# Quantised tiles turned by DMA transposes instead of TensorE

## What was changed

The quantised gate and up halves of tiles 2 to 13 are written as 16-bit numbers to `q`, and one DMA transpose of 128x1024 elements on SyncE's queue turns them into `q_turned`; inter tiles 0 to 11 go the same way through `qi` and `qi_turned` (128x256 elements). The products read the turned copies directly. TensorE still turns gate and up of tiles 0, 1, 14 and 15 (`EDGE_TILES`) and inter tiles 12 to 15, with their evictions on ScalarE. The integers are now carried as multiples of 2^-24 (`UNIT`). Gate and up have lag 4 and come first in TensorE's slot, the addition of x and the store lag 7; down alternates between two banks.

```diff
-LAG = dict(mix=0, y=0, xs=1, amax=2, scale=2, quant=2, turn=3, qT=3, gate_up=3, gate=4, silu=4, siluw=4, up=4,
-           inter=4, xi=4, amax_i=5, scale_i=5, quant_i=5, turn_i=6, qiT=6, down=6, res=6)
+UNIT = 2.0**-24
+ROUND_MAGIC = (1.5 * 2.0**23 + float(0x6600)) * UNIT
+LAG = dict(mix=0, y=0, xs=1, amax=2, scale=2, quant=2, turn=2, turn_by_tensor=3, gate_up=4, gate=4, silu=4, siluw=4, up=4,
+           inter=4, xi=4, amax_i=5, scale_i=5, quant_i=5, turn_i=5, down=6, res=7)
...
+    BY_TENSOR = LAST - 3
+    EDGE_TILES = (0, 1, LAST - 1, LAST)
...
+    Q_BUFS, TURN_BUFS = 2, 3
...
         def down_bank(c):
+            if c < BY_TENSOR:
+                return bank[:, 6 + c % 2, :]
...
-            for c in range(T - 1):
-                wait_tile(sp, res_done, c)
-                sp.dma_start(out_tiles[c], res[:, c % RES_BUFS, :]).then_inc(out_stored[c % RES_BUFS], 16)
+            for s in range(LAG["turn"], T - 1 + LAG["res"]):
+                c = s - LAG["turn"]
+                if c < T and c not in EDGE_TILES:
+                    wait_tile(sp, qu_done, c)
+                    wait_tile(sp, gu_done, c - TURN_BUFS)
+                    sp.dma_start_transpose(q_turned[:, c % TURN_BUFS],
+                                           q[:, c % Q_BUFS].rearrange("p n h -> p (n h)")).then_inc(q_turned_in[c % TURN_BUFS], 16)
+                c = s - LAG["turn_i"]
+                if 0 <= c < BY_TENSOR:
+                    wait_tile(sp, qi_done, c)
+                    wait_tile(sp, down_done, c - TURN_BUFS)
+                    sp.dma_start_transpose(qi_turned[:, c % TURN_BUFS], qi[:, c % Q_BUFS, :]).then_inc(inter_turned[c % TURN_BUFS], 16)
+                if has(s, "res"):
+                    c = s - LAG["res"]
+                    wait_tile(sp, res_done, c)
+                    sp.dma_start(out_tiles[c], res[:, c % RES_BUFS, :]).then_inc(out_stored[c % RES_BUFS], 16)
...
             def quantise(c, half, done):
-                nc.scalar.activation(xs[:, c % XS_BUFS, half, :], xs[:, c % XS_BUFS, half, :], ACT.Copy, bias=ROUND_MAGIC,
-                                     scale=gu_scale(rscales, c, half)).then_inc(done, 1)
+                if c in EDGE_TILES:
+                    nc.scalar.activation(xs[:, c % XS_BUFS, half, :], xs[:, c % XS_BUFS, half, :], ACT.Copy, bias=ROUND_MAGIC,
+                                         scale=gu_scale(rscales, c, half)).then_inc(done, 1)
+                else:
+                    wait_q_turned(act, c - Q_BUFS)
+                    nc.scalar.activation(q[:, c % Q_BUFS, half, :], xs[:, c % XS_BUFS, half, :], ACT.Copy,
+                                         scale=gu_scale(rscales, c, half)).then_inc(done, 1)
...
             def quantise_inter(c):
                 rscales_ready(act, c + SCALE_I_SLOT)
-                nc.scalar.activation(xi[:, c % XI_BUFS, :], xi[:, c % XI_BUFS, :], ACT.Copy, bias=ROUND_MAGIC,
-                                     scale=inter_scale(rscales, c)).then_inc(qi_done, 1)
+                if c < BY_TENSOR:
+                    wait_turned(act, c - Q_BUFS)
+                    nc.scalar.activation(qi[:, c % Q_BUFS, :], xi[:, c % XI_BUFS, :], ACT.Copy,
+                                         scale=inter_scale(rscales, c)).then_inc(qi_done, 1)
+                else:
+                    nc.scalar.activation(xi[:, c % XI_BUFS, :], xi[:, c % XI_BUFS, :], ACT.Copy, bias=ROUND_MAGIC,
+                                         scale=inter_scale(rscales, c)).then_inc(qi_done, 1)
 
...
             for s in range(3, DRAIN):
                 if has(s, "silu"):
                     silu(s - LAG["silu"])
-                if has(s, "qiT"):
-                    evict_qiT(s - LAG["qiT"])
-                if has(s, "qT") and s > LAG["qT"]:
-                    c = s - LAG["qT"]
-                    wait_tile(act, tr_done, c)
-                    wait_tile(act, gu_done, c - 2)
-                    nc.scalar.activation(qT[:, c % 2].rearrange("p c n -> p (c n)"), tr_ps[c % 2], ACT.Copy,
-                                         bias=-HALF_OFFSET).then_inc(qT_done, 1)
+                c = s - LAG["turn_by_tensor"]
+                if c in EDGE_TILES[1:-1]:
+                    wait_tile(act, tr_done, edge(c))
+                    nc.scalar.activation(qT[:, edge(c) % 2].rearrange("p c n -> p (c n)"), tr_ps[c % 2], ACT.Copy,
+                                         scale=UNIT, bias=-HALF_OFFSET * UNIT).then_inc(qT_done, 1)
...
             def down(c, between=None):
-                wait_tile(pe, qiT_done, c)
+                if c < BY_TENSOR:
+                    wait_turned(pe, c)
+                    turned_c = qi_turned[:, c % TURN_BUFS]
+                else:
+                    pe.wait_ge(qiT_done, c - BY_TENSOR + 1)
+                    turned_c = qiT[:, c % 2]
                 if c == 0:
                     pe.wait_ge(wd_split, PARTS - 1)
-                if c < LAST - 2:
+                if c < BY_TENSOR:
+                    wait_tile(pe, res_done, c - 2)
...
+                if c in EDGE_TILES:
+                    wait_tile(pe, qT_done, edge(c))
+                    turned_c = qT[:, edge(c) % 2]
+                else:
+                    wait_q_turned(pe, c)
+                    turned_c = q_turned[:, c % TURN_BUFS]
...
             def steps(parts):
                 for s in range(AHEAD, DRAIN):
-                    if has(s, "turn"):
-                        turn_tile(s - LAG["turn"])
-                    if has(s, "turn_i"):
-                        turn_inter(s - LAG["turn_i"])
+                    if has(s, "gate_up"):
+                        gate_up(s - LAG["gate_up"], parts)
+                    if s - LAG["turn_by_tensor"] in EDGE_TILES[:-1]:
+                        turn_tile(s - LAG["turn_by_tensor"])
                     if has(s, "mix") and s > AHEAD:
                         mix_tile(s)
                     if has(s, "down"):
                         down(s - LAG["down"])
-                    if has(s, "gate_up"):
-                        gate_up(s - LAG["gate_up"], parts)
+                gate_up(LAST - 1, parts)
```

More of the change, by code:

```diff
@@ L22 @@
 HALF_OFFSET = 1536.0
-ROUND_MAGIC = 1.5 * 2.0**23 + float(0x6600)
-LAG = dict(mix=0, y=0, xs=1, amax=2, scale=2, quant=2, turn=3, qT=3, gate_up=3, gate=4, silu=4, siluw=4, up=4,
-           inter=4, xi=4, amax_i=5, scale_i=5, quant_i=5, turn_i=6, qiT=6, down=6, res=6)
+UNIT = 2.0**-24
+ROUND_MAGIC = (1.5 * 2.0**23 + float(0x6600)) * UNIT
+LAG = dict(mix=0, y=0, xs=1, amax=2, scale=2, quant=2, turn=2, turn_by_tensor=3, gate_up=4, gate=4, silu=4, siluw=4, up=4,
+           inter=4, xi=4, amax_i=5, scale_i=5, quant_i=5, turn_i=5, down=6, res=7)
 SCALE_I_SLOT = LAG["scale_i"] - LAG["scale"]
@@ L119, in adaln_ffn_kernel @@
         xs = sb("xs", [P, XS_BUFS, 2, H])
+        q = sb("q", [P, Q_BUFS, 2, H], FP16)
+        q_turned = sb("q_turned", [P, TURN_BUFS, 2 * HC, P], FP16)
         qT = sb("qT", [P, 2, 2 * HC, P], BF16)
@@ L123, in adaln_ffn_kernel @@
         xi = sb("xi", [P, XI_BUFS, I])
+        qi = sb("qi", [P, Q_BUFS, I], FP16)
+        qi_turned = sb("qi_turned", [P, TURN_BUFS, IC, P], FP16)
         qiT = sb("qiT", [P, 2, IC, P], BF16)
@@ L214, in adaln_ffn_kernel @@
         qi_done = sem("qi_done")
+        q_turned_in = [sem(f"q_turned_in_{b}") for b in range(TURN_BUFS)]
+        inter_turned = [sem(f"inter_turned_{b}") for b in range(TURN_BUFS)]
         tri_done = sem("tri_done")
@@ L229, in wait_tile, with wait_turned, wait_q_turned, edge @@
                 eng.wait_ge(s, c + 1)
+        def wait_turned(eng, c):
+            if c >= 0:
+                eng.wait_ge(inter_turned[c % TURN_BUFS], 16 * (c // TURN_BUFS + 1))
+        def wait_q_turned(eng, c):
+            if c >= 0 and c not in EDGE_TILES:
+                eng.wait_ge(q_turned_in[c % TURN_BUFS], 16 * len([t for t in range(c % TURN_BUFS, c + 1, TURN_BUFS) if t not in EDGE_TILES]))
+        def edge(c):
+            return EDGE_TILES.index(c)
         def has(s, stage):
@@ L343, in smooth_inter @@
                 wait_tile(pool, inter_done, c)
-                wait_tile(pool, tri_done, c - XI_BUFS)
+                if c - XI_BUFS < BY_TENSOR:
+                    wait_tile(pool, qi_done, c - XI_BUFS)
                 nc.gpsimd.tensor_tensor(xi[:, c % XI_BUFS, :], inter[:, c % 2, :], inv_i, ALU.mult).then_inc(xi_done, 1)
@@ L356, in _ @@
                     wait_tile(pool, y_done, c)
-                    wait_tile(pool, tr_done, c - XS_BUFS)
+                    if c - XS_BUFS in EDGE_TILES:
+                        wait_tile(pool, tr_done, edge(c - XS_BUFS))
+                    else:
+                        wait_tile(pool, qu_done, c - XS_BUFS)
                     nc.gpsimd.tensor_tensor(xs[:, c % XS_BUFS, 0:halves],
@@ L421, in evict_qiT @@
             def evict_qiT(c):
-                wait_tile(act, tri_done, c)
-                wait_tile(act, down_done, c - 2)
+                act.wait_ge(tri_done, c - BY_TENSOR + 1)
```

(54 more changed lines are left out.)

## What the kernel has to compute

```python
out = jnp.einsum('boi,bih->boh', agg_w, x) + agg_b[:, :, None]      # conditional mix
def _dynamic_quant(x, inv_smooth):
    xs = x.astype(jnp.float32) * inv_smooth
    scale = jnp.maximum(jnp.max(jnp.abs(xs), axis=-1, keepdims=True) / QMAX, 1e-08)
    q = jnp.clip(jnp.round(xs / scale), -QMAX, QMAX)
    return (q, scale)
qg, sg = _dynamic_quant(x_flat, inv_gate)                           # [2048, 512]
qu, su = _dynamic_quant(x_flat, inv_up)
gate_out = _quant_gemm(qg, sg, w_gate, s_wgate)                     # to [2048, 256]
up_out = _quant_gemm(qu, su, w_up, s_wup)
inter = jnp.clip(jax.nn.silu(gate_out) * up_out, -10, 10).astype(jnp.bfloat16)
qi, si = _dynamic_quant(inter, inv_inter)
return x + _quant_gemm(qi, si, w_down, s_wdown)                     # to [2048, 512]
```

## The kernel as it stood

| what | value |
|---|---|
| time, median of 3 runs | 93.77 us (93.65 to 94.73) |
| profiled execution, its own time | 93.76 us |
| its span in the profile | 92.0 us |
| PE busy | 77.9 us (85%) |
| DVE (VectorE) busy | 71.2 us (77%) |
| ACT (ScalarE) busy | 70.6 us (77%) |
| POOL (GpSimd) busy | 58.1 us (63%) |
| chain that ended last | PE 53%, DVE 21%, ACT 9% |
| mean granted TensorE clock | 0.992 |

### Its profile

How to read it: one execution, slowest core, us unless ns; L and a number is a source line. 1 busy time by engine, 2 the same in 40 slices (tenths; PEclk the granted TensorE clock), 3 DMA queues, 4 the chain that set the end, 5 groups by cost and what they waited for, 6 DMA issues and landing times.

```text
span 92.0 us, 1791 instructions
## 1 busy us (share of the span) xinstructions
PE 77.9 (85%) x578; PEld 38.5 (42%) x585; DVE 71.2 (77%) x160; ACT 70.6 (77%) x131; POOL 58.1 (63%) x55
## 2 busy tenths in 40 slices
PE   3998998665888899999999999999999779897820
PEld 1432820213343363635546362554636446442410
DVE  2079373639779879999998999999899999799840
ACT  6187067996999998998999899899989898833300
POOL 1000694497699896897989789798978983320000
PEclk9999999999999999999999999999999999999996
DMA  2999999999000003032030303203030320300372
GB/s 46 255 308 361 400 405 395 387 387 348 17 0 0 0 4 125 1 113 104 10 114 0 114 0 125 101 13 114 0 115 6 114 105 9 114 4 0 132 266 73
DMA packets 6490, 11.92 MB, mean 130 GB/s; under 512 B 752, under 2 KB 1264, under 8 KB 6480
## 3 DMA queue, kind: packets, MB, share of 16 engines
q1 hardware_dynamic: 6480, 11.79, 35.9%
HBM read 7.59 MB, written 4.19 MB: 128 GB/s over the span
## 4 chain that ended last, share of the span: by engine, by line
PE 53%; DVE 21%; ACT 9%; issue 7%; DMA 4%; POOL 2%; SPq 0%; DVEq 0%; POOLq 0%; ACTq 0%
PE bank L682 16%; PE bank L724 13%; PE bank L744 9%; PE bank L696 6%; DVE amax L578 5%; DMA mix<-mix_stack 4%; ACT xs L395 4%; PE bank L663 3%; PE bank L706 2%; ACT y L391 2%; DVE bank L492 2%; DVE mix L515 2%; DVE amax L487 2%; DVE glu L482 2%; PE bank L775 2%
## 5 line engine op out<-in xcount | busy, mean ns | idle before, releaser
L358 POOL TENSOR_TENSOR xs<-y,row_sb 128x1024 f32<-128x1024 bf16 (+1 forms) x16 | 33.9, 2122 | 2.5 <-ACT y L391 2.5
L724 PE MATMUL bank<-wd,qiT 128*128 128x512 bf16 x83 | 21.4, 388 | 2.5 <-ACT qiT L424 1.6
L395 ACT ACTIVATE xs<-xs,rscales 128x512 f32<-128x512 f32 x32 | 21.4, 723 | 1.6 <-DVE rscales L478 1.5
L682 PE MATMUL bank<-x_sb,blocks_all 32*32 32x512 f32 x128 | 18.3, 650 | 1.0 <-ACT y L391 0.6
L744 PE MATMUL bank<-wgu,qT 128*128 128x256 bf16 x128 | 17.2, 275 | 1.5 <-ACT qT L414 0.9
L578 DVE TENSOR_REDUCE amax<-xs 128x2 f32<-128x1024 f32 x15 | 18.2, 1213 | 0.3
L340 POOL TENSOR_TENSOR glu<-glu,row_sb 128x256 f32<-128x256 f32 x15 | 10.9, 728 | 9.1 <-ACT glu L419 7.7
L744 PEld LDWEIGHTS bank<-wgu,qT 128*128 128x128 bf16 x128 | 12.0, 96 | 8.5 <-ACT qT L441 2.1
L724 PEld LDWEIGHTS bank<-wd,qiT 128*128 128x128 bf16 x90 | 7.6, 96 | 18.2 <-ACT qiT L424 10.4
L441 ACT ACTIVATE qT<-bank 128x1024 bf16<-128x1024 f16 x14 | 14.2, 1016 | 0.4 <-PE bank L696 0.4
L696 PE MATMUL bank<-eyes,xs 128*128 128x128 f16 x128 | 10.8, 220 | 2.0 <-ACT xs L395 1.6
(11 more groups left out here) (66 smaller groups left out, 66.2 us busy)
## 6 DMA issues: line engine op xcount, KB each, us to landing
x_sb<-x SPq DMA_DIRECT2D x16, 256.0 KB, 9.0
out<-res SPq DMA_DIRECT2D x15, 256.0 KB, 2.1
wgu<-w_gate_up SPq DMA_DIRECT2D x2, 512.0 KB, 6.8
wd<-w_down SPq DMA_DIRECT2D x1, 512.0 KB, 4.9
row_sb<-rows SPq DMA_DIRECT2D x1, 512.0 KB, 6.8
mix<-mix_stack SPq DMA_DIRECT2D x1, 396.0 KB, 4.0
row_sb<-rows SPq DMA_DIRECT2D x1, 384.0 KB, 8.3
row_sb<-rows SPq DMA_DIRECT2D x1, 256.0 KB, 5.1
```

The costliest lines, as they stand in the source:

```text
L358: nc.gpsimd.tensor_tensor(xs[:, c % XS_BUFS, 0:halves], y[:, c % Y_BUFS, :].unsqueeze(1).broadcast_to((P, halves, H)), inv_gu[:, 0:halves] ...
L395: nc.scalar.activation(xs[:, c % XS_BUFS, half, :], xs[:, c % XS_BUFS, half, :], ACT.Copy, bias=ROUND_MAGIC, scale=gu_scale(rscales, c, ha ...
L682: last = nc.tensor.matmul(mix_ps[c % 2][quarter, :], blocks_all[quarter, c, :], x_sb[quarter, c, :], start=True, stop=True)
L724: last = nc.tensor.matmul(down_bank(c), qiT[:, c % 2, i, :], top_half(wd[:, n, i]), start=(n == 0 and i == 0), stop=(n == PARTS - 1 and i ...
```

## Timing with the edit

Run time went up by 14.9%.

The changed kernel takes 109.22 us (median of four runs, 107.49 to 114.69) against 94.25 us (four runs, 93.65 to 94.95) for the kernel before on the same chip: 1.149 times as long, 95% interval 1.142 to 1.157. The profiled execution took 108.07 us, its span is 106.3 us against 92.0. The two longest of the four runs, 110.36 and 114.69 us, had a mean granted clock of 0.953 and 0.894, where the profiled one had 0.979; they are left out of the ratio.

The account below looks back on a forecast made before the run. The prediction took a ring through the in-order queues as the bound: 6.65 us plus a wait of 3.6 us per two slots, so 5.1 us a slot, 1.1 us more in 12 slots, +13 us: 106.5 us, range 97 to 122.

Parts of the forecast that it names:

- ring of dependences: Through the in-order queues, from down's first weights to the scaling of the inter tile two on: 6.81 us, 0.15 loose.
- A slot cannot take less than half of 6.65 us plus the wait: In mid-kernel, two slots take at least 6.65 us plus the time from scaled inter tile to turned copy.
- The wait would be 3.6 us: From scaled inter tile to DMA-turned copy: 3.6 us, where about 1.26 us was had before; slot 5.1 us.
- TensorE's and ScalarE's lighter queues give nothing back: In the slots, transposes taken from TensorE and two evictions from ScalarE win no time against the added wait.
- The ends change little: At the kernel's start and end, little change; the +13 us was counted over 12 slots.
- The other side, 92.8 us: the transposes come in before down: DMA transposes come in well before down, lighter engines save some 0.1 us a slot; faster by over 2% given 0.05.

## Review

### Why the prediction was right

The forecast was 106.5 us, range 97 to 122, slower by 13 us; the kernel takes 109.22 us against 94.25.

**The main cause: the turned inter tile comes 2.1 us later (3.33 us after it was scaled instead of 1.26), and that delay lies in a ring of dependences that closes once in two slots.** Down waits for the turned inter tile; in TensorE's queue the next gate and up stand behind down; VectorE's gate, amax and reciprocal wait for those; then ScalarE quantises two halves and scales the inter tile two on. In the kernel before a slot took 4.03 us where the wait was 1.26; with the wait of 3.33 us it takes 5.0 us. By the starts of VectorE's gates ten slots lost 10.8 of the 14 us in all: they took 5.08 us each on average, with two turns in which the wait was longer still, against 4.00. What two slots take less that wait is within 0.03 us the same in each kernel that turns inter tiles by DMA, once the clock is allowed for:

| kernel | wait for the turned inter tile, us | two slots, us | difference, us |
|---|---|---|---|
| before | 1.26 | 8.07 | 6.81 |
| inter tiles alone by DMA | 2.35 | 9.02 | 6.67 |
| as changed | 3.33 | 10.01 | 6.68 |
| as changed, the two longer turns | 3.92 and 4.25 | 10.61 and 10.92 | 6.69 and 6.67 |
| gate and up transposes issued twice | 4.69 | 13.37 | 8.68; 6.68 without the 2.00 us of TensorE's half clock |
| the same, with five extra matmuls ahead of each wait | 4.70 | 11.36 | 6.66 |

In the kernel before, the 6.81 us hold 0.15 us in which ScalarE was behind and the ring was not the limit alone. With down moved one slot later, both kinds of transposes kept, the kernel took 99.64 us with slots of 4.17 us; with gate and up alone turned by DMA it took 97.53 us (95.02 to 99.12) with slots of 4.05 us. Over the same tiles the kernel before has 3.99 us and the changed kernel 5.02.

Point by point:

- *A slot cannot take less than half of 6.65 us plus the wait.* Held: 6.68 us in the changed kernel, 6.67 with the inter tiles alone by DMA.
- *The wait would be 3.6 us.* It was 3.33 us. The sum was put together wrongly, though. I let the larger transpose hold up the smaller by its moving time, taken three times that of a store; no run shows that factor. What held it up was the issue: SyncE's queue is busy for 1.23 us with the larger one, so the smaller, ready at 57.40, is issued at 58.35, and lands 2.3 us on. That 3.6 lies within 0.3 us of 3.33 is luck.
- *TensorE's and ScalarE's lighter queues give nothing back.* Held. TensorE has 6.8 us and ScalarE 11.8 us less to do, and the slots are as long as the ring.
- *The ends change little.* This step failed: the fill lost 3.1 us. About 1.5 us of them are TensorE's first wait for a DMA-turned gate and up tile (2.81 us), and 1.3 us come with a granted clock of 0.50 ahead of the first transpose. Those 1.3 us aren't the change's: three kernels with the same instructions up to there kept a clock of 1.00 and lost at most 0.2 us by then. The span grew by 14.3 us where 13 was forecast: ten slots were lengthened instead of twelve, but the fill came on top. So the total, 109.22 us against 106.5, is near for reasons that offset each other in part.
- *The other side, 92.8 us: the transposes come in before down.* It did not happen. Down waited for its DMA in all 12 slots, 21.3 us in all by the group of its matmuls. Even with down one slot later the kernel stayed slower than before, in part since a second ring, through the 3.2 to 3.5 us of the gate and up transposes, takes 8.2 to 8.5 us for two slots.

Was it the load of the transposes? The full load with down a slot later gives slots of 4.17 us, so the load itself costs 0.2 us a slot at most. Was it TensorE's clock? Five extra matmuls ahead of each wait for a turned inter tile left the changed kernel at 109.83 us and its slots at 5.0 us. The clock, at the upper of its two levels (2.4 GHz) in the slots of the changed kernel's profiled execution, matters beyond it: with the gate and up transposes issued twice, and so the wait at 4.69 us, TensorE idled 4.57 us and fell to the lower one (1.2 GHz), and the slot became 6.7 us; kept at work in the wait, 5.7 us. The Trainium skill, in "TensorE: Matmul & The Clock Gate", section "Why this matters for your kernels", advises against long idle gaps between bursts of matmuls. In the slots the traces agree: the clock fell in the wait of 4.57 us and held once that wait was filled, and it held in the profiled execution of the changed kernel, whose waits ahead of down were at most 2.6 us. In the fill, TensorE's wait for the first turned gate and up tile was 2.81 us in the changed kernel, with a clock of 1.00 behind it, and 3.03 us with the extra matmuls ahead of down, with a clock of 0.50 behind it. The clock of 0.50 from 24 to 26 us in the changed kernel came without any wait of over 1 us in the 6 us before; what set it off is open.

### What to carry to other kernels

Before work is moved from a full engine to a DMA, look for the rings that go through the in-order queues, and count in how many slots each closes: where such a ring is already the limit, a wait added to a ring of two slots costs half of itself in every slot, however much work leaves the engines. Give such a DMA a slot of its own first; here a consumer one slot later brought the loss from 14.9% to 5.7%, but no gain: the next ring (gate and up by DMA) stood right behind, and the fill and the end lost time as well. Of two DMAs in one queue, put the issue time of the first into the wait of the second.

### What the runs showed that I had not expected

- The issue of a DMA transpose held SyncE's queue for nearly the same time at both sizes: 1.23 us for 128x1024 elements (256 KB), 1.20 us for 128x256 (64 KB), against 0.57 us for most 256 KB stores; one issue of the larger took 2.16 us. The Trainium skill, in "Advanced Engine Details and Errata", section "X-Bar Transpose (TRN2)", calls transposes as fast as regular DMAs. Here that doesn't hold for the time to landing: 3.2 us for the transpose of 256 KB, 2.3 us for the store of as much, 2.3 us for a transpose of a quarter. (The transposes go from SBUF to SBUF, the stores to HBM.)
- The DMA transposes bring many small packets: 22,618 in all against 6,490, of them 16,880 under 512 B against 752.
- Doubling one transpose cost 1.7 us a slot, and 1.0 of it was the granted clock: half of the 2.00 us by which down and gate and up grew in two slots.
- A landing was now and then up to 1.4 us late (3.69 us where 2.3 is usual), and the ring passed the whole of it on: in the changed kernel with TensorE kept at work two slots took 11.37 us there, and 10.0 in the turns on both sides. Why it was late isn't known.
